# Attention's output projection moved from each window to each pixel in the next stage

**Trace summary.** How to read it: one execution, slowest core, us unless ns; L and a number is a source line. 1 busy time by engine, 2 the same in 40 slices (tenths; PEclk the granted TensorE clock), 3 DMA queues, 4 the chain that set the end, 5 groups by cost and what they waited for, 6 DMA issues and landing times. The chain is left out here.

```text
span 8711.1 us, 169365 instructions
## 1 busy us (share of the span) xinstructions
PE 7805.5 (90%) x49333; PEld 3831.7 (44%) x49333; DVE 6081.5 (70%) x12076; ACT 4993.1 (57%) x7652; POOL 1996.1 (23%) x2821
## 2 busy tenths in 40 slices
PE   2997999999999999996999889997776999979998
PEld 0333555555555555553222235553222444434444
DVE  6336888888888888885444446664444888868887
ACT  1995777777777777775676742222111444434443
POOL 0002444444444444443332222220000000000000
PEclk9998999999999999998899999998887999989999
DMA  7673334433443344332899999999999122112220
GB/s 272 202 213 99 113 115 130 122 114 114 128 125 113 114 127 127 114 113 76 252 284 277 279 264 309 311 309 275 286 266 246 29 58 58 43 44 58 58 58 29
DMA packets 1122688, 1376.94 MB, mean 158 GB/s; under 512 B 122498, under 2 KB 930626, under 8 KB 1103810
## 3 DMA queue, kind: packets, MB, share of 16 engines
q1 hardware_dynamic: 855424, 1149.91, 45.4%
q0 software_dynamic: 30672, 110.12, 5.0%
q10 hardware_dynamic: 236530, 116.22, 4.5%
HBM read 605.70 MB, written 483.26 MB: 125 GB/s over the span
## 5 line engine op out<-in xcount | busy, mean ns | idle before, releaser
L661 DVE TENSOR_REDUCE at_mx<-at_psS 128x2 f32<-128x512 f32 x2888 | 1920.5, 685 | 474.9 <-PE at_psS L484 443.2
L583 ACT ACTIVATE at_pr<-at_psT 128x1024 f32<-128x1024 f32 x1444 | 1441.7, 1027 | 88.7 <-PE at_psT L494 88.2
L484 PE MATMUL at_psS<-at_ks,at_qs 96*128 96x256 bf16 x5776 | 1120.0, 275 | 21.3 <-DVE at_mx L661 7.5
L494 PE MATMUL at_psT<-at_qs,at_ks 98*128 98x256 bf16 x5776 | 872.1, 273 | 16.4 <-ACT at_pr L583 1.4
L1203 PE MATMUL cv_ps<-cv_hin,cv_band 128*128 128x390 f32 x2304 | 774.5, 495 | 79.2 <-POOL cv_band L1191 73.0
L484 PEld LDWEIGHTS at_psS<-at_ks,at_qs 96*128 96x128 bf16 x5776 | 478.0, 98 | 823.8 <-DVE at_mx L661 393.2
L506 PE MATMUL at_psO<-at_pr,at_vs 128*32 128x256 f32 x11552 | 773.0, 385 | 0.1
L1241 DVE TENSOR_TENSOR cv_z<-cv_d,cv_hin 64x1152 f32<-64x1152 f32 x384 | 549.1, 1430 | 294.7 <-ACT cv_d L1220 288.7
L1326 PE MATMUL ct_ps<-ct_zin,ct_w 96*96 96x512 f32 x1024 | 566.5, 717 | 169.4 <-DVE ct_out L1355 143.0
L1631 ACT ACTIVATE cl_fsq<-cl_ps_p 128x512 f32<-128x512 f32 x512 | 303.6, 593 | 693.0 <-PE cl_ps_p L1504 692.9
L744 POOL CAST at_parts<-at_rest 128x512 f32 (+1 forms) x361 | 220.9, 612 | 1746.8 <-DVE at_rest L682 1729.4
(11 more groups left out here) (216 smaller groups left out, 13834.9 us busy)
## 6 DMA issues: line engine op xcount, KB each, us to landing
at_qs<-at_parts SPq DMA_DIRECT2D x2166, 64.0 KB, 2.5
at_ks<-at_parts SPq DMA_DIRECT2D x2166, 64.0 KB, 2.5
cv_hin<-hidden SPq DMA_DIRECT2D x192, 594.0 KB, 5.4
hidden_sum<-cv_z ACTq DMA_DIRECT2D x192, 576.0 KB, 6.9
ct_zin<-hidden_sum SPq DMA_DIRECT2D x126, 768.0 KB, 14.7
hidden<-ex_hida SPq DMA_DIRECT2D x72, 1056.0 KB, 5.8
at_ys<-y_normed POOLq DMA_DIRECT2D x152, 384.0 KB, 6.6
stats_xin<-x SPq DMA_DIRECT2D x24, 2048.0 KB, 7.2
```

The lines of the kernel that those rows point to most:

```text
L484: mm = nc.tensor.matmul(psS[:, u % 2, (h % 2) * TOK:(h % 2 + 1) * TOK], qs[0:KQ, m, h, b * TOK + nt * P:b * TOK + nt * P + P], ks[0:KQ, m, ...
L494: mm = nc.tensor.matmul(psT[:, u % 2, h % 2, kt * TOK:(kt + 1) * TOK], ks[0:KM, m, h, b * TOK + kt * P:b * TOK + kt * P + P], qs[0:KM, m, ...
L583: nc.scalar.activation(pr[:, u].rearrange("p h k n -> p h (k n)"), psT[:, u % 2, :, :], ACT.Exp).then_inc(t_exp, 1)
L661: nc.vector.tensor_reduce(mx[:, 2 * hp:2 * hp + 2, b * 2 + nt], psS[:, u % 2, :].rearrange("p (h k) -> p h k", h=2), AX.X, ALU.max).then_i ...
```

**Starting point.**

| | us |
|---|---|
| median of 3 runs | 8724.83 (8693.64 to 8725.95) |
| profiled execution, its own time | 8712.84 |
| span of its trace | 8711.1 |
| mean granted TensorE clock, share of full speed | 0.955 |
| PE busy / DVE busy / ACT busy / POOL busy | 7805.5 / 6081.5 / 4993.1 / 1996.1 |
| windows' projection on PE (L553), 722 matmuls | 760.2 to 4070.2 of the span |

**Computes.**

```python
# layer 0; x is (2, 96, 256, 256) f32, y = group norm of x
tops = lefts = [0, 14, ..., 238, 240]        # 19 x 19 = 361 overlapping windows of 16x16 pixels
tok = crops of y                              # (b*n, 256, 96)
q, k, v = (layernorm(tok) @ w for w in (wq, wk, wv))      # 4 heads, 16/16/24 wide
scores = einsum('bhnd,bhmd->bhnm', q, k) / sqrt(16)
out = softmax(scores) @ v                     # heads side by side: (b*n, 256, 96)
tok = out @ wproj + tok
acc = scatter-add of the windows' tok back to pixels
x2 = acc * fh * fw                            # 0.5 for each axis where two windows overlap
y2 = gelu(layernorm(x2) @ fc1_w + fc1_b)      # 192 channels
...
# depthwise 5x5, fc2, residual; then layer 1 (clustering)
```

**Modification.** The matmul by `wp` leaves the attend stage, with ScalarE's copy of its result out of PSUM (`pw`). GpSimd gathers the normalised output of the heads itself, `rcp`, now two buffers deep, on 128 partitions (four heads of 32 rows, of which 24 hold values), and `attended` has 128 channels in place of 96. The expand stage loads the 96 rows that hold values with four transfers in place of one, and multiplies each block of 512 pixels by `wproj` into a single PSUM buffer `pp`; VectorE's sum reads `pp` in place of `ain`. The sums of a step, which VectorE made all four ahead of its normalising operations, are now made two and two between them.

```diff
 # attend, TensorE
-                if has(t - 3):
-                    after(pe, o_n, 1, t - 3, 1)
-                    if has(t + 2):
-                        after(pe, qk_hi, 1, t + 2, 1)
-                        after(pe, qk_rest, 1, t + 2, 1)
-                    else:
-                        after(pe, nmt_sb, 1, min(t, NP))
-                    nc.tensor.matmul(psM[0:C, :], wp[:], rcp[:], start=True, stop=True).then_inc(p_mm, 1)
                 scores(5)
 # attend, ScalarE
-                if has(t - 3):
-                    after(act, p_mm, 1, t - 3, 1)
-                    after(act, acc, 2, t - 3)
-                    nc.scalar.copy(pw[:], psM[0:C, :]).then_inc(p_sb, 1)
 # attend, VectorE
-                    nc.vector.tensor_tensor(rcp[:], os_[:], rcp[:], ALU.mult).then_inc(o_n, 1)
+                    nc.vector.tensor_tensor(rcp[:, (m - 3) % 2], os_[:], rcp[:, (m - 3) % 2], ALU.mult).then_inc(o_n, 1)
...
-                    after(dve, p_mm, 1, t - 2)
+                    after(dve, acc, 2, t - 3)
-                    nc.vector.stream_shuffle(rcp[:], os_[:], [DV] * VW).then_inc(spread, 1)
+                    nc.vector.stream_shuffle(rcp[:, m % 2], os_[:], [DV] * VW).then_inc(spread, 1)
 # attend, GpSimd
-                after(pool, p_sb, 1, p, 1)
+                after(pool, o_n, 1, p, 1)
...
-                o3 = pw[:].rearrange("c (r w) -> c r w", w=PS)
+                o3 = one(rcp, p % 2).rearrange("c (r w) -> c r w", w=PS)
 # expand, loads
-                    sp.dma_start(ain[:, m, :].rearrange("c (b n) -> c b n", b=B), a4[:, :, cols]).then_inc(loaded[m], 16)
+                    for h in range(HEADS):
+                        sp.dma_start(ain[h * DV:(h + 1) * DV, m, :].rearrange("c (b n) -> c b n", b=B),
+                                     a5[h, 0:DV, :, cols]).then_inc(loaded[m], 16)
 # expand, TensorE
+            def project(t, n, s):
+                if s == 0:
+                    pe.wait_ge(loaded[n], ARR * stack_count(t, n, U))
+                after(pe, summed, NT, t, s)
+                nc.tensor.matmul(pp[:], wp[:], ain[:, n, s * T:(s + 1) * T], start=True, stop=True).then_inc(projected, 1)
...
                 for b in range(B):
+                    if b == 0 and has(t + 1):
+                        project(t + 1, n, 0)
                     if has(t - 1):
                         hidden_a(t - 1, o, 2 * b)
                     if has(t + 1):
                         centre(t + 1, n, 2 * b)
+                        project(t + 1, n, 2 * b + 1)
                     if has(t - 1):
                         hidden_a(t - 1, o, 2 * b + 1)
                     if has(t + 1):
                         centre(t + 1, n, 2 * b + 1)
                     if has(t):
                         share(t, b)
+                    if b == 0 and has(t + 1):
+                        project(t + 1, n, 2)
                     if has(t - 1):
                         hidden_b(t - 1, o, b)
 # expand, VectorE
-                    for s in range(NT):
+                for b in range(B):
+                    for s in (2 * b, 2 * b + 1):
+                        if not has(t + 1):
+                            continue
                         sl = slice(s * T, (s + 1) * T)
+                        after(dve, projected, NT, t + 1, s + 1)
                         nc.vector.scalar_tensor_tensor(
-                            out=tin[:, n, sl], in0=xin[:, n, sl], scalar=e.gain0[:, s // 2:s // 2 + 1], in1=ain[:, n, sl],
+                            out=tin[:, n, sl], in0=xin[:, n, sl], scalar=e.gain0[:, s // 2:s // 2 + 1], in1=pp[:],
                             op0=ALU.mult, op1=ALU.add).then_inc(summed, 1)
-                if has(t):
-                    for s in range(NT):
+                    for s in (2 * b, 2 * b + 1):
                         # the normalising operation of block s, as before
```

More of the change, by code:

```diff
@@ L403, in stage_attend @@
         ys = sb("ys", [C + 1, 2, B, PS, W])
-        av = sb("av", [C, 2, B * PS, W])
+        av = sb("av", [P, 2, B * PS, W])
         xw = sb("xw", [C + 1, 2, T2])
@@ L407, in stage_attend @@
         wv = sb("wv", [C + 1, HEADS, VW])
-        wp = sb("wp", [P, C])
-        w_in = sb("w_in", [C, 2 * QK + C])
         n1w, n1b = sb("n1w", [C, 1]), sb("n1b", [C, 1])
-        half = sb("half", [C, 1])
+        half = sb("half", [P, 1])
         rest = sb("rest", [P, T2])
@@ L422, in stage_attend @@
         os_ = sb("os", [P, T2])
-        rcp = sb("rcp", [P, T2])
-        pw = sb("pw", [C, T2])
+        rcp = sb("rcp", [P, 2, T2])
+        w_in = rcp[0:C, 0, 0:2 * QK + C]
         psS = ctx.enter_context(nc.psum_tensor("at_psS", [P, 2, T], F32))
@@ L436, in stage_attend @@
         maxrow = [sem(f"maxrow{m}") for m in range(U)]
-        t_mm, t_exp, pv_mm, o_sb, spread, d_ln, d_rcp, o_n, p_mm, p_sb, acc, fin = (
-            sem(n) for n in ("t_mm", "t_exp", "pv_mm", "o_sb", "spread", "d_ln", "d_rcp", "o_n", "p_mm", "p_sb", "acc", "fin"))
+        t_mm, t_exp, pv_mm, o_sb, spread, d_ln, d_rcp, o_n, acc, fin = (
+            sem(n) for n in ("t_mm", "t_exp", "pv_mm", "o_sb", "spread", "d_ln", "d_rcp", "o_n", "acc", "fin"))
         a = e.aps
@@ L452, in _ @@
                 sp.dma_start(d, s).then_inc(w_loaded, 16)
-            sp.wait_ge(ready, 1)
-            for h in range(HEADS):
-                sp.dma_start(wp[h * VW:h * VW + DV, :], a["L0_conv_wproj"][h * DV:(h + 1) * DV, :]).then_inc(w_loaded, 16)
             def step(t, m, has):
@@ L476, in _ @@
             pe.wait_ge(w_done, 1)
-            nc.tensor.matmul(psM[C:C + 1, 0:2 * QK + C], n1b[:], w_in[:], start=True, stop=True).then_inc(w_bias, 1)
+            nc.tensor.matmul(psM[C:C + 1, 0:2 * QK + C], n1b[:], w_in, start=True, stop=True).then_inc(w_bias, 1)
             pe.wait_ge(w_done, 6)
@@ L527, in step @@
                         after(pe, v_sb, 1, t + 1, 1)
-                    if has(t - 4):
-                        after(pe, p_sb, 1, t - 4, 1)
                     after(pe, nm2, 1, t - 1, 1)
@@ L563, in step @@
                     after(pe, qk_rest, 1, t + 2, 1)
-                    if has(t - 3):
-                        after(pe, p_sb, 1, t - 3, 1)
                     for g in range(4):
@@ L591, in step @@
                     after(act, spread, 1, t - 3, 1)
-                    nc.scalar.activation(rcp[:], rcp[:], ACT.Ln).then_inc(d_ln, 1)
+                    nc.scalar.activation(rcp[:, (m - 3) % 2], rcp[:, (m - 3) % 2], ACT.Ln).then_inc(d_ln, 1)
                 if has(t - 1):
@@ L597, in step @@
                     after(act, d_ln, 1, t - 3, 1)
-                    nc.scalar.activation(rcp[:], rcp[:], ACT.Exp, scale=-1.0).then_inc(d_rcp, 1)
+                    nc.scalar.activation(rcp[:, (m - 3) % 2], rcp[:, (m - 3) % 2], ACT.Exp, scale=-1.0).then_inc(d_rcp, 1)
                 if has(t + 2):
@@ L630, in by_channel @@
                 return x.rearrange("c (d h) -> c h d", h=HEADS)
-            nc.vector.memset(wp[:], 0.0).then_inc(ready, 1)
             nc.vector.memset(ys[C:C + 1], 1.0).then_inc(ready, 1)
@@ L637, in _ @@
             nc.vector.tensor_copy(identb[:], e.ident[:]).then_inc(ready, 1)
-            dve.wait_ge(w_loaded, 16 * (5 + HEADS))
+            dve.wait_ge(w_loaded, 16 * 5)
             dve.nop().then_inc(w_done, 1)
-            dve.wait_ge(ready, 6)
+            dve.wait_ge(ready, 5)
             nc.vector.tensor_scalar(by_channel(wqk[0:C, 0:QK]), by_head(w_in[:, 0:QK]), n1w[:], DQ ** -0.5,
@@ L698, in step @@
                                                    op0=ALU.mult, op1=ALU.subtract).then_inc(nm2, 1)
-            pipeline(dve, NP, U, 2, 3, step)
+            pipeline(dve, NP, U, 2, 3, step, peel=4)
         @block.gpsimd
@@ L771, in halve @@
                 two = one(av, i % 2)[:, :, STEP * (first + 1):STEP * (last + 1)].rearrange("c r (k s) -> c r k s", s=STEP)[:, :, :, 0:2]
-                nc.gpsimd.tensor_tensor(two, two, half[:].unsqueeze(1).unsqueeze(1).to_broadcast([C, B * PS, last - first, 2]),
+                nc.gpsimd.tensor_tensor(two, two, half[:].unsqueeze(1).unsqueeze(1).to_broadcast([P, B * PS, last - first, 2]),
                                         ALU.mult).then_inc(fin, 1)
@@ L790, in finish @@
                     dup = mine[:, :, LAST:LAST + PS - 2]
-                    nc.gpsimd.tensor_tensor(dup, dup, half[:].unsqueeze(1).to_broadcast([C, B * PS, PS - 2]),
+                    nc.gpsimd.tensor_tensor(dup, dup, half[:].unsqueeze(1).to_broadcast([P, B * PS, PS - 2]),
                                             ALU.mult).then_inc(fin, 1)
@@ L810, in finish @@
                                 top = mine[:, b * PS + r:b * PS + r + 2, :]
-                                last = nc.gpsimd.tensor_tensor(top, top, half[:].unsqueeze(1).to_broadcast([C, 2, W]), ALU.mult)
+                                last = nc.gpsimd.tensor_tensor(top, top, half[:].unsqueeze(1).to_broadcast([P, 2, W]), ALU.mult)
                         last.then_inc(fin, 1)
@@ L857, in strip @@
```

(33 more changed lines are left out.)

**Outcome.** The edit cost 1.2% of the run time.

The changed kernel takes 8817.85 us (median of 4 runs, 8797.09 to 8827.92) against 8709.24 us for the kernel before on the same chips (4 runs, 8692.88 to 8725.95). The ratio is 1.0119, 95% interval 1.0097 to 1.014: slower by 1.2%, against a forecast of 0.7% faster, and outside the range.

What follows compares the result with a forecast made beforehand. The prediction took TensorE, gated by VectorE's reduction, to bound attend, and TensorE's floor with near-limit transfers to bound expand. It summed -145 us in attend and +83 us in expand to -62 us, 8663 us, range 8570 to 8765 us.

Steps and rivals of the forecast that it cites:

- was to cost 83 us: Expand stage: a step of 16.5 us, 1.3 us more over 64 steps, adds 83 us.
- TensorE is the limit in attend, and the removed projection frees 0.91 us a window.: Attend stage: TensorE is busy nearly all the time; all of the 0.91 us over 361 windows would be 328 us.
- The next score unit comes 0.40 us sooner, so 145 us are saved.: Attend: the score unit's weights wait for VectorE's reduction of unit 3, so only 0.40 us a window comes out, 145 us.
- ScalarE's copy and the wider gather lie beside this path: Attend: removing ScalarE's copy and widening the gather lie off the path that sets the window, and get nothing.
- The four projections add 3.4 us of TensorE work a step.: Expand: four full-clock matmuls at 0.85 us each add 3.4 us a step, 218 us over 64 steps if nothing absorbs it.
- TensorE's own work is 11.9 us at full clock, so the new floor is 15.3 us.: Expand: about 14 x 0.85 = 11.9 us of TensorE work a step, plus 3.4, gives 15.3 us, close to today's step.
- a step of 16.5 us: Expand: the step expected after the change, with transfers near their limit and loads issued later.
- 15.2 us from a count of matmuls: Expand before the change: 40 matmuls a step, and 1050 in 400 us, make a step of 15.2 us.
- Idle time takes up most of it.: Expand: the added projections should for the most part fill TensorE time now idle in stalls.
- Loads are issued later since the sums are spread out.: Expand: loads can be issued only later in a step, with transfers near their limit at 0.92; step expected 16.5 us.
- All 218 us are added in expand against 145 saved, 8798 us: Rival: expand's transfer stalls stay and absorb nothing, about 8798 us; slower by over 0.5% was given 0.19.

**Why the prediction was wrong.**

The prediction said 8663 us, 0.5 to 0.7% below the kernel before; the changed kernel took 8817.85 us against 8709.24 us, ratio 1.0119. Two terms of its sum failed. The expand stage, where the projection now stands, was to cost 83 us and cost 183 (169.5 in its steps, 13.2 at its ends), and the attend stage, from which it was taken, was to save 145 us and saved 68.

The main cause is TensorE's added work in the expand stage. Four matmuls of the projection's size a step, added to the kernel before with nothing that reads them, alone brought it to 8822.41 us (ratio 1.0113, 1.008 to 1.0145), with no gain in attend, and a step from 14.94 to 16.50 us. Of the 2.69 us by which a step grew in the changed kernel (to 17.63 us), they are 1.56. Another 0.93 is the difference between that kernel and the changed one with a single load of `attended` in place of four (17.43 us a step). In the latter centring waits for sums, and sums wait for projections and are made in the new order; it is a difference of two kernels, and no run changed one of these alone. The last 0.20 us came off when one load replaced the four, which is within what the runs of one kernel differ by.

- **"TensorE is the limit in attend, and the removed projection frees 0.91 us a window."** Right, and only a part of it reaches the end, as the prediction said.
- **"The next score unit comes 0.40 us sooner, so 145 us are saved."** (0.40 x 361 is 144.) The first half held: counted from the first product with v, the unit moved from 2.37 to 1.97 us. The second half failed. Attend ended 68 us sooner, 0.19 us a window, because the next item on TensorE, the second product with v, then waited for ScalarE's exponentials, which end 0.05 us ahead of it. With one exponential made half as long, attend ended another 25 us sooner, and its shortest windows saved the full 0.39 us (9.03 to 8.64). The rest of the 145 us, about 52 us, was lost in windows that stay longer for other reasons. One of them shows in the trace: a VectorE operation stretched from 0.17 to 0.92 us beside one of GpSimd. Such stretches make about 0.05 us a window more than before (an estimate from VectorE's times), or some 20 us if each delays its window in full; the remainder was not settled.
- **"ScalarE's copy and the wider gather lie beside this path", and were given nothing.** ScalarE was busy for 4783.7 us against 4993.1, GpSimd for 2007.7 against 1996.1. No run changed either alone, and the stretched operations above show that GpSimd's work is not wholly beside the path.
- **"The four projections add 3.4 us of TensorE work a step."** By themselves they do: the undisturbed step, at full clock and with no idle time of TensorE, rose from 12.56 to 15.92 us, 3.36 us. In the changed kernel it rose by 4.08 us to 16.64 us. The prediction priced the matmuls but not the waits that come with them. VectorE's sum and the centring matmul now follow each other closely, and TensorE can't load the centring weights ahead: its weight loads sat idle for the sum 202 times in 256 centring pairs, against once with the extra matmuls alone, and two of the four pairs of a step then start 1.00 us behind the item in front instead of 0.86. How much of this is the projection in front of each sum and how much the new order of the sums stays open: the new order alone, in the kernel before, lengthened the shortest step from 12.56 to 13.54 us.
- **"TensorE's own work is 11.9 us at full clock, so the new floor is 15.3 us."** This is the step that failed in expand. 14 items at 0.85 us were assumed. An undisturbed step of the kernel before has 13 items and takes 12.56 us, since the shares, the variance and the hidden matmuls of 64 columns take 0.99 to 1.04 us each. The floor was 16.64 us, and a step of 16.5 us could not be reached. The step before was read too long as well, 15.2 us from a count of matmuls, where GpSimd's sums give 14.94, so that even 16.5 us would have been 1.56 us more and not 1.3.
- **"Idle time takes up most of it."** Stalls and lower clock fell from 2.38 to 0.99 us a step, so they took 1.39 of the 4.08 us, a third and not most (with the extra matmuls alone they fell to 0.58 us, 1.80 of 3.36, while the granted clock rose from 0.91 to 0.98). The forecast had 15.3 + 1.2, so the term left for stalls was about right and the error lay in the floor.
- **"Loads are issued later since the sums are spread out."** This was the wrong place to look for the cost of the order. The new order alone cost 0.31 us a step (8709.53 us, ratio 1.0019, 1.0005 to 1.0033), and what its trace shows is centring matmuls that wait for the sums (81.4 us for their weights from 4200 to 5050 us, against 11.2 before). The four loads of 24 rows, from the wider `attended`, cost 0.97 us a step without projections (8688.83 us, 15.91 against 14.94 us), and were given nothing in the sum. Under the heavier TensorE 0.20 us of it shows, which is not clear of the noise.
- **"All 218 us are added in expand against 145 saved, 8798 us"**, named as the strongest way to the other side, is near the measured time, but not by its mechanism. The work added was larger, 4.08 us a step or 261 us, idle time absorbed 89 of it, and attend saved 68 in place of 145.

**What to carry to other kernels.**

Work moved off a full engine saves only until the next item that waits: follow the row of items past the first gate, and look at how closely the releaser of each one behind it ends. When an engine of the receiving stage is 90% busy, as TensorE was here, take its floor from an undisturbed step of the trace, item by item, and not from one item's price times their number; a stall shown as idle time can absorb at most the difference between the mean step and that one. A new item whose result is needed within the same step can cost more than its own time: here the items that wait for it, in the new order that it brought, made the undisturbed step 0.72 us longer than four matmuls that nothing read (16.64 against 15.92 us).

**What the runs showed that was not expected.**

- Four loads of 24 rows instead of one of 96, for the same bytes but from a tensor of 128 channels, made a step without projections longer by 0.97 us (14.94 to 15.91 us, 6.5%), while the mean share of the transfer engines fell from 0.92 to 0.85 and the granted clock from 0.91 to 0.86.
- VectorE's new order alone, with no projection, made the shortest step 0.98 us longer (12.56 to 13.54 us) and the mean step only 0.31.
- TensorE's stalls in expand cost twice, once as idle time and once by the clock behind it. In the kernel before, after an idle time of 5.5 us (4606.9 to 4612.4) the granted clock was at 0.50, which is the lower level, 1.2 GHz, and the centring pair took 2.02 us instead of 1.02. The kernel with more matmuls was idle less and had 0.98 of full clock against 0.91.
- The attend stage lost 361 projections and the expand stage gained 256 of the same 512 columns, so TensorE has fewer instructions in the end (49,123 against 49,333), and the kernel is slower.
